# Row loads ahead of weight loads, a predicated first inversion level, and an identity-less-inverse tile from POOL

### What does this kernel compute?

```python
def step(S, inp):                       # attention, for every token t
    S = S * exp(gt)
    for i in range(3):
        kS = einsum('bhd,bhde->bhe', k_i, S)
        S = S + b_i * (k_i[..., None] * (v_i - kS)[:, :, None, :])
    return S, einsum('bhd,bhde->bhe', qt, S)

x = layernorm(x + attention(x))         # B, T, D = 2, 2048, 256
for e in range(8):                      # experts, F = 816, each token in its top 2
    h = silu((x @ gw[e].T + gb[e]) * (x @ uw[e].T + ub[e]))
    y += w[e] * (h @ dw[e].T + db[e])
x = layernorm(x + y)
```

### What was edited?

Three parts. In the expert stage the rows of slot j+1 are issued ahead of the biases and weights of slot j. In the attention, level 0 no longer multiplies by a mask and adds the identity; a predicated copy writes the masked half-columns of `n_high` into a tile `first` that holds the identity from the setup on. `invt` is then written for the first time at level 1, for all 128 columns instead of half of them. For the residual, POOL forms `rest` = identity - `inv`, and one product with the identity carries it, where two products carried the identity and the negated inverse. On POOL the two new operations stand ahead of `square`.

```diff
 turn0(g):
-    turn_units(g, invt[g]).then_inc(l0_turned, 1)
+    turn_units(g, first[g]).then_inc(l0_turned, 1)
 level_t(l, g):
-    last = mm(packed(bank[4 + g][...], l), invt[g][:, u], half(xs_lev...), ...)
+    last = mm(packed(bank[4 + g][...], l), (invt if l > 1 else first)[g][:, u], half(xs_lev...), ...)
 level_tt(l, g):
-    last = mm(packed(bank[3][:, u * HP:(u + 1) * HP], l), xs_lev[g][l - 1][:, u], half(invt[g][:, u], l, 1), ...)
+    if l == 1:
+        last = mm(bank[3][:, u * P:(u + 1) * P], xs_lev[g][0][:, u], first[g][:, u], start=True, stop=True)
+    else:
+        last = mm(packed(bank[3][:, u * HP:(u + 1) * HP], l), xs_lev[g][l - 1][:, u], half(invt[g][:, u], l, 1), ...)
 residual(g):
-    mm(flat, ident16[:], rep16[:].rearrange("p a b -> p (a b)"), start=True, stop=False)
-    mm(flat, negid16[:], inv[g][:].rearrange("p a b -> p (a b)"), start=False, stop=False)
+    pe.wait_ge(rest_made, 2 * nb + g + 1)
+    mm(flat, ident16[:], rest[g][:].rearrange("p a b -> p (a b)"), start=True, stop=False)
 keep_tt(l, g):
+    if l == 1:
+        a(invt[g][:].rearrange("p a b -> p (a b)"), bank[3][:], ACT.Copy).then_inc(tt_kept, 1)
+    else:
         a(half(invt[g][:], l, 1), packed(halves(bank[3]), l), ACT.Copy).then_inc(tt_kept, 1)
 level0(g):
-    v.tensor_tensor(invt[g][:], n_high[g][:], mask_sb[:, 0, None, :].broadcast_to([P, 4, P]), ALU.mult)
-    dve.wait_ge(l0_step, 2 * nb + g + 1)
-    v.tensor_tensor(invt[g][:], invt[g][:], rep16[:], ALU.add).then_inc(l0_made, 1)
+    dve.sem_inc(x_waited, 1)
+    v.copy_predicated(half(first[g][:], 0, 1),
+                      half(mask_sb[:, 0, None, :].broadcast_to([P, 4, P]), 0, 1).bitcast(U16),
+                      half(n_high[g][:], 0, 1)).then_inc(l0_made, 1)
 POOL:
+    def less_inverse(g):
+        pool.wait_ge(t_kept, 2 * LV * nb + 2 * (LV - 1) + g + 1)
+        tt(rest[g][:], rep16[:], inv[g][:], ALU.subtract).then_inc(rest_made, 1)
     gated_out()
+    less_inverse(0)
+    less_inverse(1)
     square()
 SyncE, experts:
+    def load_rows(j):
+        row = sp.value_load(plan[0:1, 0, j:j + 1], ...)
+        if j >= 2:
+            sp.wait_ge(x_turned, j - 1)
+        sp.dma_start(rows[j % 2][:], x_slots[bass.ds(row, TS), :]...).then_inc(x_in[j % 2], 16)
     for j in range(NSLOT):
-        row = sp.value_load(...)
-        if j >= 2:
-            sp.wait_ge(x_turned, j - 1)
-        sp.dma_start(rows[i][:], x_slots[bass.ds(row, TS), :]...).then_inc(x_in[i], 16)
+        if j == 0:
+            load_rows(0)
+        if j + 1 < NSLOT:
+            load_rows(j + 1)
```

More of the change, by code:

```diff
@@ L400, in build @@
             xs = [sb(f"xs{g}", [P, 4, P], F16) for g in range(2)]
+            rest = [sb(f"rest{g}", [P, 4, P], F16) for g in range(2)]
+            rest_made = sem("rest_made")
+            first = [sb(f"first{g}", [P, 4, P], F16) for g in range(2)]
             xs_lev = [[sb(f"xs_lev{g}_{l}", [P, 4, P], F16) for l in range(1, LEVELS)] for g in range(2)]
@@ L700, in level_t @@
                             for u in range(4):
-                                last = mm(packed(bank[4 + g][:, u * HP:(u + 1) * HP], l), invt[g][:, u],
+                                last = mm(packed(bank[4 + g][:, u * HP:(u + 1) * HP], l), (invt if l > 1 else first)[g][:, u],
                                           half(xs_lev[g][l - 1][:, u], l, 0), start=True, stop=True)
@@ L712, in level_tt @@
                             for u in range(4):
-                                last = mm(packed(bank[3][:, u * HP:(u + 1) * HP], l), xs_lev[g][l - 1][:, u],
-                                          half(invt[g][:, u], l, 1), start=True, stop=True)
+                                if l == 1:
+                                    last = mm(bank[3][:, u * P:(u + 1) * P], xs_lev[g][0][:, u], first[g][:, u], start=True, stop=True)
+                                else:
+                                    last = mm(packed(bank[3][:, u * HP:(u + 1) * HP], l), xs_lev[g][l - 1][:, u],
+                                              half(invt[g][:, u], l, 1), start=True, stop=True)
                             last.then_inc(tt_made, 1)
@@ L955, in keep_tt @@
                             act.wait_ge(tt_made, nth(l, g) + 1)
-                            a(half(invt[g][:], l, 1), packed(halves(bank[3]), l), ACT.Copy).then_inc(tt_kept, 1)
+                            if l == 1:
+                                a(invt[g][:].rearrange("p a b -> p (a b)"), bank[3][:], ACT.Copy).then_inc(tt_kept, 1)
+                            else:
+                                a(half(invt[g][:], l, 1), packed(halves(bank[3]), l), ACT.Copy).then_inc(tt_kept, 1)
                         @skip(sb_)
@@ L1051, in _ @@
                     for g in range(2):
+                        v.tensor_copy(first[g][:], rep16[:])
                         for l in range(1, LEVELS):
@@ L1108, in level0 @@
                             dve.wait_ge(high_made, 2 * nb + g + 1)
-                            v.tensor_tensor(invt[g][:], n_high[g][:], mask_sb[:, 0, None, :].broadcast_to([P, 4, P]), ALU.mult)\
-                                .then_inc(l0_step, 1)
-                            dve.wait_ge(l0_step, 2 * nb + g + 1)
-                            v.tensor_tensor(invt[g][:], invt[g][:], rep16[:], ALU.add).then_inc(l0_made, 1)
+                            dve.sem_inc(x_waited, 1)
+                            v.copy_predicated(half(first[g][:], 0, 1),
+                                              half(mask_sb[:, 0, None, :].broadcast_to([P, 4, P]), 0, 1).bitcast(U16),
+                                              half(n_high[g][:], 0, 1)).then_inc(l0_made, 1)
                         @skip(sb_)
@@ L1245, in low @@
                             tt(n_low[g][:], n_t[g][:], n_high[g][:], ALU.subtract).then_inc(low_made, 1)
+                        @skip(sb_)
+                        def less_inverse(g):
+                            pool.wait_ge(t_kept, 2 * LV * nb + 2 * (LV - 1) + g + 1)
+                            tt(rest[g][:], rep16[:], inv[g][:], ALU.subtract).then_inc(rest_made, 1)
                         @skip(sd)
@@ L1615, in _ @@
         def _(sp):
+            def load_rows(j):
+                row = sp.value_load(plan[0:1, 0, j:j + 1], min_val=0, max_val=E * B * T - TS)
+                if j >= 2:
+                    sp.wait_ge(x_turned, j - 1)
+                sp.dma_start(rows[j % 2][:], x_slots[bass.ds(row, TS), :].rearrange("(s p) d -> p s d", p=P))\
+                    .then_inc(x_in[j % 2], 16)
             for j in range(NSLOT):
                 i = j % 2
-                row = sp.value_load(plan[0:1, 0, j:j + 1], min_val=0, max_val=E * B * T - TS)
+                if j == 0:
+                    load_rows(0)
+                if j + 1 < NSLOT:
+                    load_rows(j + 1)
                 e = sp.value_load(plan[0:1, 1, j:j + 1], min_val=0, max_val=E - 1)
-                if j >= 2:
-                    sp.wait_ge(x_turned, j - 1)
-                sp.dma_start(rows[i][:], x_slots[bass.ds(row, TS), :].rearrange("(s p) d -> p s d", p=P)).then_inc(x_in[i], 16)
                 if j >= 2:
```

### Where does the old version spend its time?

The page is one execution under the profiler, slowest core; times in us unless marked ns, Lnnn a source line. Parts: engine busy times, 40 slices in busy tenths (PEclk is TensorE's granted clock), DMA queues, the critical chain, the costliest instruction groups (busy, mean ns, idle before and its releaser), DMA issues. The chain is left out here.

```text
span 5692.0 us, 152497 instructions
## 1 busy us (share of the span) xinstructions
PE 4832.8 (85%) x50692; PEld 4188.1 (74%) x50692; DVE 3876.0 (68%) x10067; ACT 3659.1 (64%) x9026; POOL 1047.9 (18%) x975
## 2 busy tenths in 40 slices
PE   1999999899999999999999998999999765788882
PEld 0788788788887878888788787787877654676772
DVE  3788787787877878777787777887777522333335
ACT  2777777777777777777777777777777511444441
POOL 2122222222222222222222222211111013000004
PEclk6999999999999999999999999999999897898896
DMA  5222222222222222222222222221222132554443
GB/s 193 60 65 65 64 64 66 73 69 64 64 65 64 76 66 64 64 64 67 72 68 64 64 65 75 63 51 51 51 54 57 33 98 93 178 185 163 171 177 124
DMA packets 322339, 474.76 MB, mean 83 GB/s; under 512 B 85888, under 2 KB 267136, under 8 KB 302720
## 3 DMA queue, kind: packets, MB, share of 16 engines
q1 hardware_dynamic: 304784, 436.99, 26.2%
q0 software_dynamic: 6144, 16.79, 0.9%
q10 hardware_dynamic: 10608, 10.23, 0.5%
HBM read 351.96 MB, written 107.75 MB: 81 GB/s over the span
## 5 line engine op out<-in xcount | busy, mean ns | idle before, releaser
L1077 DVE SCALAR_TENSOR_TENSOR conv_acc<-bank,c_cur,conv_acc 128x256 f32<-128x256 f32 x2688 | 1284.3, 478 | 25.8 <-ACT conv_acc L894 5.7
L606 PE MATMUL bank<-x_cur,w_cur 128*128 128x259 f16 (+1 forms) x6144 | 896.2, 284 | 69.7 <-DMA g_cur<-g_parts 66.8
L951 ACT ACTIVATE inv<-bank 128x256 f16<-128x256 f32 x1536 | 605.7, 394 | 279.4 <-PE bank L701 257.9
L606 PEld LDWEIGHTS bank<-x_cur,w_cur 128*128 128x128 f16 (+1 forms) x6144 | 610.1, 105 | 154.4 <-DMA g_cur<-g_parts 67.7
L1133 DVE CAST_PREDICATED xs_lev<-mask,bank 128x256 f16<-128x256 uint16 x1536 | 658.2, 428 | 40.2 <-PE bank L690 3.8
L956 ACT ACTIVATE invt<-bank 128x256 f16<-128x256 f32 x1536 | 605.8, 394 | 13.9 <-PE bank L713 0.2
L749 PE MATMUL bank<-state,kq_t 128*128 128x128 f32 x2048 | 504.4, 330 | 121.2 <-issue 83.6
L1238 POOL TENSOR_TENSOR squares<-kq_t 128x1024 f32<-128x1024 f32 x128 | 242.4, 1894 | 1919.8 <-ACT kq_t L906 1919.8
L1146 DVE SCALAR_TENSOR_TENSOR state<-state,t_cur,bank 128x128 f32<-128x128 f32 x1024 | 352.7, 344 | 271.3 <-PE bank L771 266.9
L1140 DVE SCALAR_TENSOR_TENSOR rhs<-bank,t_cur,v_rows 128x128 f32<-128x128 f32 x1024 | 353.0, 345 | 268.6 <-issue 154.5
L894 ACT ACTIVATE conv_acc<-bank,c_cur 128x256 f32<-128x256 f32 x896 | 420.9, 470 | 173.8 <-PE bank L606 173.4
(11 more groups left out here) (242 smaller groups left out, 11455.1 us busy)
## 6 DMA issues: line engine op xcount, KB each, us to landing
w_cur<-w_parts_scratch SPq DMA_DIRECT2D x128, 1024.0 KB, 6.8
ew<-e_parts_scratch SPq DMA_DIRECT2D x117, 896.0 KB, 5.5
x_cur<-x_parts_scratch SPq DMA_DIRECT2D x128, 259.0 KB, 7.1
x_slots<-no_rows SPq DMA_DIRECT2D x128, 256.0 KB, 6.4
e_parts_scratch<-e_pair SPq DMA_DIRECT2D x96, 224.0 KB, 2.9
y_scratch<-y_buf SPq DMA_DIRECT2D x128, 128.0 KB, 2.3
y_in<-y_scratch SPq DMA_DIRECT2D x32, 512.0 KB
rows<-x_slots SPq DMA_DIRECT2D x39, 256.0 KB, 5.0
```

The source lines that it names most:

```text
L606: last = mm(bank[c % 2][:, 0:PW], w_cur[res][:, wp, k, c * P:(c + 1) * P].bitcast(BF16 if wp else F16), x_cur[res][:, xp, k, 0:PW].bitcast ...
L951: a(half(inv[g][:], l, 0), packed(halves(bank[4 + g]), l), ACT.Copy).then_inc(t_kept, 1)
L1077: v.scalar_tensor_tensor(acc, bank[c % 2][:, i:i + TB], c_cur[res][:, c, i:i + 1], acc, ALU.mult, ALU.add).then_inc(tap_step if i < TAPS - ...
```

### How long did it take before?

| | before |
|---|---|
| median of three runs | 5690.37 us |
| profiled execution, own time | 5693.82 us |
| its span in the profile | 5692.0 us |
| mean granted TensorE clock | 0.919 of full speed |
| PE busy | 4832.8 us (85%) |
| PEld busy | 4188.1 us (74%) |
| DVE busy | 3876.0 us (68%) |
| ACT busy | 3659.1 us (64%) |
| POOL busy | 1047.9 us (18%) |

### What did the forecast say?

PE was taken to bound both stages, 92% busy in the attention and 83% in the expert slots. From 5690 us, 170 for experts and 165 for attention came off, giving 5355 us, 8 times in 10 between 5250 and 5490.

### Did it help?

Faster: a run takes 5.8% less time than it did.

The changed kernel takes 5353.71 us (median of 4 runs, 5338.29 to 5368.74) against 5684.57 us before (median of 4 runs, 5666.03 to 5709.33): a ratio of 0.9415, 95% interval 0.9367 to 0.9464.

A forecast was written before the change was run, and what follows sets the result against it.

The forecast's parts named there:

- 115 us of waits for rows: Expert slots: rows issued a slot earlier are there when PE needs them, so about 115 us of its waits go.
- 55 us of clock that falls after them: Expert slots: the granted clock, averaging 0.90, recovers about 1.5 us a slot once the waits go, so 55 us.
- right after each wait: Expert slots: the clock falls to its 1.2 GHz level right after each PE wait for rows.
- nine slots: Expert slots: a tenth of 200 us over nine slots is 2.2 us a slot, of which about 1.5 returns.
- The wait for the right side of unit 1 goes: Attention: PE's wait for the right side of unit 1, 1.28 us each over 115 bodies, yields 1.2 us.
- The clock gives back 0.8 us a block: Attention: about half of the 1.7 us a body that the clock of 0.95 costs comes back, 0.8 us.
- POOL's subtraction ahead of each residual costs 0.45 us twice: Attention: POOL's subtraction stands between the last evacuation and each residual, so PE waits perhaps 0.45 us twice a body.
- a predicated copy like L1133's costs 0.43, so 2.6 us a body leave DVE: Attention, level 0: a 0.43 us copy replaces operations of 0.908 + 0.842 us a group, freeing 2.6 us a body.
- The forecast way to end slower: Attention: POOL's subtraction, slowed beside DVE, delays the norms some 3 us a body, giving about 5900 us; slower by over 0.5%: 0.03.

### Why was the prediction right on the time, and where it missed?

The measured time, 5353.71 us, lies 1 us from the predicted 5355. That closeness is luck: four executions of the changed kernel spread over 30 us, the attention gained 16 us less than forecast, the experts 2 more, and the median before came out 5684.57 us, 6 below the 5690 that the prediction started from. The main cause of the outcome is two of the three parts. The predicated first level, which lets VectorE start the right side of unit 1 sooner, alone made the kernel 218 us faster (ratio 0.9612, interval 0.9581 to 0.9642). The row loads ahead of the weights, which take away 36 waits of TensorE in the expert slots and the falls of its clock, alone made it 167 us faster (ratio 0.9707, 0.9672 to 0.9742). The third part, the identity less the inverse formed on POOL, alone made it 70 us slower (ratio 1.0127, 1.0091 to 1.0163). The product of the three ratios is 0.9449, within the interval of the whole change (0.9367 to 0.9464), so the runs show no dependence between the parts.

**Experts: predicted 170 us, measured 172.** The terms were 115 us of waits for rows and 55 us of clock that falls after them. Measured between the first and the last down product, idle time of PE fell by 111 us and its busy time for the same products by 62 us, with the granted clock going from a mean of 0.91 to 1.00. Two readings behind the clock term were off, though its size came out near. The prediction has the clock fall "right after each wait"; it fell during or just after 28 of 36, and did not with the other 8. And 200 us hold not nine slots but about eleven (706.7 us over 38 slots is 18.6 us each), so a tenth of them is 1.9 us a slot and not 2.2; of that the waits gave back 1.7 where 1.5 was expected. With the row loads alone changed, that stretch took 534.5 us, as in the whole change (534.4). The DMA engines could take the pace, as forecast: their share rose from 0.48 to 0.65, 170 to 225 GB/s, and PE did not come to wait for weights in any way that counts (2.5 us in all).

**Attention: predicted 165 us, measured 149.** In the medians of the whole kernel the predicated first level alone gained 218 us and the subtraction on POOL alone cost 70, together 148. Three of the four steps below held.

- *The wait for the right side of unit 1 goes (1.2 us a block).* It did: ahead of the product that takes it PE waited 147 us in 115 blocks before, and 3.5 us in 113 after.
- *The clock gives back 0.8 us a block.* It rose from 0.95 to 0.97: 5% of 33.9 us was lost before, 3% of 32.8 is lost now, so by this estimate 0.7 us came back.
- *POOL's subtraction ahead of each residual costs 0.45 us twice.* It did: from start to start, over all 256 residuals, it cost 0.46 us each, 0.91 a block, more than the 0.42 us of products that it saves. The difference, 0.49 us a block or 63 us in all, lies between what the part cost the kernel when it was the only change (70 us, 55.7 of them in the attention) and beside the other two (48 us by the ratios).
- *The step that failed: "a predicated copy like L1133's costs 0.43, so 2.6 us a body leave DVE".* The copy took 1.13 us, so 2 x (0.908 + 0.842 - 1.130) = 1.2 us left VectorE. The masked copy that served as the model reads one input from PSUM; the new one has its mask and its data both in SBUF and runs while POOL forms `n_low`, the low parts of the unit matrices. With POOL's work moved to a later point in the block, the same copy took 0.420 us. The trace before held the warning: the addition that the copy replaces, both inputs in SBUF too, took 1.26 us where POOL was working and 0.43 where it was not, and 0.842 is the mean over both. The forecast of the time survived, since the wait that went was 1.28 us a block and even a copy of 1.13 us in place of two operations moved the right side of unit 1 early enough. An upper bound of what the slow copy still cost is the gain of the whole kernel in that run, in which POOL's other work moved too: a ratio of 0.9349 against 0.9415, about 37 us, with intervals that touch.

The Trainium skill, "GPSIMD Engine Reference" (Specifications), lists the SBUF interfaces as shared with VectorE, with contention against VectorE instructions that have two SBUF inputs or run in a two-port performance mode. The trace agrees: 1.130 us beside POOL and 0.420 without it for the copy with two SBUF inputs, and for the one with an input in PSUM 0.441 beside POOL and 0.426 without it. The runs do not separate the two conditions.

One cost was not priced at all. ACT writes all 128 columns of `invt` at level 1, in 0.595 us instead of 0.394, and PE now waits 36.2 us in all for it ahead of the next level. It belongs to the predicated first level: with that part alone the wait is 36.2 us too.

The forecast way to end slower, POOL holding up `square` and with it the norms, did not happen: no wait of PE for `squares` appears after the change.

### What carries over to other kernels?

Take the cost of a VectorE operation from one with its operands in the same memories and with the same work on GpSimd beside it; if both inputs lie in SBUF, put it where GpSimd is idle. A mean over many executions can hide two durations, so look at the shortest and the longest. An elementwise step handed to an idle engine is not free when it stands between an evacuation and the product that needs it: set its whole latency, measured from start to start, against the product it saves. A wait in a stage bound by TensorE can cost more than itself, as the clock may fall with it; here waits of 3.1 us a slot took another 1.7 in the mean.

### What did the hardware show that was not expected?

- A predicated copy of 128x256 half-precision elements from SBUF took 0.420 us (0.415 to 0.428) while GpSimd was idle and 1.130 us (0.904 to 1.362) while it worked on two 128x512 operations of 1.25 us each.
- The idle time that the profile shows ahead of a matmul understates a stall: ahead of the residuals 75 us are shown and 117 us are lost by the starts, over 256 of them.
- With the row loads alone changed, the granted clock of the expert slots is 1.00 from end to end at 99.9% busy. In the kernel with the first level alone, whose row loads are as before, the same slots took 692.9 us instead of 706.7, at 0.93 instead of 0.91. There the clock fell with 23 of the 36 waits and the stretch had 92.2 us at 1.2 GHz; in the kernel before it fell with 28 and had 122.9 us. Half of the difference is 15 us, as much as the slots gained. The waits themselves are alike (109.2 and 110.9 us), and the runs do not say what decides whether the clock falls.
